# A vision tower's feed-forward product: transposed by the DMA engines or by TensorE

### Which function is being tuned?

```python
h = patchify(x) @ W.T + b                       # 128 images x 196 tokens, 768 -> 256
h = h + attention(layernorm(h))                 # 8 local and 8 global heads, gated
z = layernorm(h)
gate = silu(bitlinear(z, w_gate))               # 256 -> 1024
up = bitlinear(z, w_up)                         # 256 -> 1024
h = h + bitlinear(gate * up, w_down)            # 1024 -> 256

def bitlinear(x, w):                            # both sides quantised
    scale = 127.0 / clip(max(abs(x), axis=-1), 1e-5)
    xq = clip(round(x * scale), -128, 127) / scale
    ws = 1.0 / clip(mean(abs(w)), 1e-5)
    wq = clip(round(w * ws), -1, 1) / ws
    return xq @ wq.T
```

### What was edited?

`turn_prod` is no longer a TensorE step. It is a DMA transpose issued by SyncE from `p16` into a new tile `pti` in SBUF, and `keep_prod_t` converts from there. `quantise` waits for the transfer that read its buffer, in place of the transposes. `low_global` on GpSimd is now called for each half. TensorE now also waits for the upper part of the tokenizer's weights before its first product. The lists of calls of all engines are in another order.

```diff
+        pti = sb("pti", [P, 2, NK, P], I16)
...
+            def turn_prod(t):
+
+                sp.wait_ge(S["p16_ready"], t + 1)
+                free(sp, S["ptt_ready"], t - 1)
+                n = tile_rows(t)
+                sp.dma_start_transpose(pti[:, t % 2, :, 0:n], p16[0:n, t % 2, :]
+                                       ).then_inc(S[f"turned{t % 2}"], 16)
...
-            def turn_prod(t, b):
-
-                pe.wait_ge(S["p16_ready"], t + 1)
-                n = tile_rows(t)
-                o = bank[b][:, :].bitcast(BF16)
-                for k in range(NK):
-                    m = pe.transpose(o[:, k * P:k * P + n], p16[0:n, t % 2, k * P:(k + 1) * P].bitcast(BF16), id_b[0:n, 0:n])
-                m.then_inc(S["pt_ps"], 1)
...
-                free(act, S["pt_ps"], t - 1)
+                free(act, S[f"turned{t % 2}"], 16 * (t // 2))
...
-            def keep_prod_t(t, b):
-
-                dve.wait_ge(S["pt_ps"], t + 1)
+            def keep_prod_t(t):
+
+                dve.wait_ge(S[f"turned{t % 2}"], 16 * (t // 2 + 1))
                 free(dve, S["dn_ps"], t - 1)
                 n = tile_rows(t)
-                dve.tensor_copy(ptt[:, t % 2, :, 0:n],
-                                bank[b][:, :].bitcast(I16).rearrange("p (k c) -> p k c", k=NK)[:, :, 0:n]).then_inc(S["ptt_ready"], 1)
+                dve.tensor_copy(ptt[:, t % 2, :, 0:n], pti[:, t % 2, :, 0:n]).then_inc(S["ptt_ready"], 1)
```

More of the change, by code:

```diff
@@ L543, in embed_high @@
                 for k in range(KP):
+                    if t == 0 and k % (KP // 2) == 0:
+                        pe.wait_ge(S["w_hi_ready"], 1 + k // (KP // 2))
                     mm(o, x_hi[:, t % XB, k, 0:n], w_hi[:, k, :], start=(k == 0), stop=False)
@@ L823, in _ @@
-            compress(1, 1)
-            embed_low(8, 2)
-            project_global(0, 1)
+            turn_ln1(0, 3)
+            turn_ln1(1, 4)
+            setup(5)
+            turn_ln1(2, 6)
+            embed_high(3, 7)
+            embed_low(3, 7)
+            embed_high(4, 0)
+            embed_low(4, 0)
+            turn_ln1(3, 1)
+            weight_total(0, 2)
+            pe.wait_ge(S["ln1t_ready"], 1)
+            turn_ln1(4, 3)
+            pe.wait_ge(S["ln1t_ready"], 2)
+            project_qk(0, 4)
@@ new lines, in _ @@
+            pe.wait_ge(S["bo_ready"], 1)
+            project_qk(1, 5)
+            project_v(0, 6)
+            weight_total(1, 7)
+            compress(0, 0)
+            embed_high(5, 1)
+            embed_low(5, 1)
+            pe.wait_ge(S["scaled"], 1)
+            embed_high(6, 2)
+            pe.wait_ge(S["ln1t_ready"], 5)
+            embed_high(7, 3)
+            embed_low(6, 2)
+            embed_low(7, 3)
+            pe.wait_ge(S["rest_ready"], 1)
+            turn_ln1(5, 4)
+            pe.wait_ge(S["v_ready"], 1)
@@ new lines, in _ @@
+            embed_high(10, 2)
+            pe.wait_ge(S["rest_ready"], 3)
+            project_global_values(0, 6)
+            embed_high(11, 5)
+            pe.wait_ge(S["sh_read"], 1)
+            project_qk(3, 7)
+            pe.wait_ge(S["h_ready"], 9)
+            scores_t(0, 0, 4)
+            embed_low(10, 2)
+            embed_low(11, 5)
+            pe.wait_ge(S["h_ready"], 10)
+            scores_t(0, 1, 3)
+            pe.wait_ge(S["scaled"], 7)
+            scores_t(0, 2, 1)
+            pe.wait_ge(S["gv_ready"], 1)
@@ new lines, in _ @@
+            pe.wait_ge(S["s_read"], 14)
+            score(3, 5, 2)
+            score(4, 0, 3)
+            pe.wait_ge(S["s_read"], 15)
+            turn_ln1(10, 4)
+            pe.wait_ge(S["s_read"], 16)
+            score(4, 1, 5)
+            pe.wait_ge(S["s_read"], 17)
+            score(4, 2, 6)
+            pe.wait_ge(S["s_read"], 18)
+            scores_t(1, 0, 0)
+            pe.wait_ge(S["rest_ready"], 5)
+            score(4, 3, 1)
+            pe.wait_ge(S["ln1t_ready"], 11)
+            scores_t(1, 1, 4)
@@ new lines, in _ @@
+            pe.wait_ge(S["s_read"], 23)
+            turn_shifts(3, 6)
+            pe.wait_ge(S["sh_read"], 3)
+            compress(2, 2)
+            pe.wait_ge(S["s_read"], 24)
+            weigh(1, 0, 1)
+            pe.wait_ge(S["s_read"], 25)
+            scores_t(2, 0, 0)
+            turn_shifts(4, 4)
+            scores_t(2, 1, 5)
+            scores_t(2, 2, 7)
+            pe.wait_ge(S["rest_ready"], 6)
+            scores_t(2, 3, 3)
+            pe.wait_ge(S["sh_read"], 4)
+            scores_t(2, 4, 6)
@@ new lines, in _ @@
+            turn_out(2, 5)
+            pe.wait_ge(S["aot_ready"], 1)
+            turn_heads(1, 3)
+            turn_ln1(13, 7)
+            compress(3, 0)
+            pe.wait_ge(S["exp_ready"], 18)
+            turn_heads(2, 6)
+            pe.wait_ge(S["v_ready"], 3)
+            project_qk(6, 2)
+            project_global(1, 1)
+            pe.wait_ge(S["exp_ready"], 19)
+            project_out(0, 4)
+            project_out(1, 5)
+            project_global_values(1, 3)
+            pe.wait_ge(S["ln1t_ready"], 14)
@@ new lines, in _ @@
+            project_out(2, 7)
+            score(5, 0, 0)
+            score(5, 1, 6)
+            pe.wait_ge(S["rest_ready"], 7)
+            scores_t(3, 3, 2)
+            pe.wait_ge(S["pr_ready"], 1)
+            scores_t(3, 4, 4)
+            pe.wait_ge(S["grest_ready"], 4)
+            scores_t(3, 5, 1)
+            pe.wait_ge(S["pr_ready"], 2)
+            project_qk(7, 5)
+            pe.wait_ge(S["gv_ready"], 2)
+            scores_t(4, 0, 3)
+            pe.wait_ge(S["pr_ready"], 3)
+            scores_t(4, 1, 7)
@@ new lines, in _ @@
+            score(7, 1, 4)
+            pe.wait_ge(S["ao_ready"], 4)
+            score(7, 2, 5)
+            pe.wait_ge(S["ao_ready"], 5)
+            score(7, 3, 6)
+            pe.wait_ge(S["sh_read"], 6)
+            turn_heads(3, 7)
+            pe.wait_ge(S["v_ready"], 4)
+            turn_heads(4, 3)
+            pe.wait_ge(S["s_read"], 33)
+            turn_z(0, 1)
+            pe.wait_ge(S["s_read"], 34)
+            score(7, 4, 0)
+            pe.wait_ge(S["s_read"], 35)
+            score(7, 5, 2)
@@ new lines, in _ @@
+            pe.wait_ge(S["prod_ready"], 1)
+            scores_t(6, 3, 1)
+            pe.wait_ge(S["prod_ready"], 2)
+            weigh(5, 0, 5)
+            pe.wait_ge(S["s_read"], 41)
+            score(8, 3, 4)
+            pe.wait_ge(S["exp_ready"], 35)
+            score(8, 4, 2)
+            weigh(5, 1, 5)
+            pe.wait_ge(S["exp_ready"], 36)
+            score(8, 5, 3)
+            pe.wait_ge(S["exp_ready"], 37)
+            weigh(6, 0, 6)
+            scores_t(7, 0, 1)
+            weigh(6, 1, 6)
@@ new lines, in _ @@
+            pe.wait_ge(S["exp_ready"], 41)
+            scores_t(7, 5, 5)
+            pe.wait_ge(S["s_read"], 45)
+            pe.wait_ge(S["exp_ready"], 42)
+            up(1, 0, 2, 1)
+            pe.wait_ge(S["exp_ready"], 43)
+            score(9, 2, 6)
+            pe.wait_ge(S["s_read"], 46)
+            turn_shifts(8, 3)
+            pe.wait_ge(S["ao_ready"], 6)
+            score(9, 3, 0)
+            pe.wait_ge(S["s_read"], 47)
+            weigh(7, 0, 7)
+            pe.wait_ge(S["exp_ready"], 44)
@@ new lines, in _ @@
+            scores_t(9, 4, 6)
+            pe.wait_ge(S["exp_ready"], 49)
+            scores_t(9, 5, 2)
+            pe.wait_ge(S["pr_ready"], 9)
+            pe.wait_ge(S["exp_ready"], 50)
+            up(3, 0, 7, 0)
+            pe.wait_ge(S["exp_ready"], 51)
+            pe.wait_ge(S["exp_ready"], 52)
+            up(3, 1, 1, 4)
+            pe.wait_ge(S["exp_ready"], 53)
+            weigh(8, 0, 5)
+            pe.wait_ge(S["exp_ready"], 54)
+            turn_ln1(14, 3)
+            weigh(8, 1, 5)
@@ new lines, in _ @@
+            up(7, 1, 4, 5)
+            pe.wait_ge(S["dn_read"], 4)
+            down(4, 3)
+            pe.wait_ge(S["pr_ready"], 12)
+            embed_high(17, 7)
+            pe.wait_ge(S["zt_ready"], 9)
+            turn_ln1(15, 6)
+            pe.wait_ge(S["prod_ready"], 14)
+            embed_high(18, 0)
+            embed_low(17, 7)
+            pe.wait_ge(S["sg_ready"], 15)
+            down(5, 2)
+            embed_low(18, 0)
+            pe.wait_ge(S["sg_ready"], 16)
+            pe.wait_ge(S["dn_read"], 5)
@@ new lines, in _ @@
+            compress(4, 5)
+            pe.wait_ge(S["v_ready"], 5)
+            embed_high(20, 2)
+            embed_low(19, 0)
+            pe.wait_ge(S["dn_read"], 7)
+            project_qk(9, 7)
+            embed_low(20, 2)
+            pe.wait_ge(S["rest_ready"], 9)
+            turn_z(9, 1)
+            pe.wait_ge(S["prod_ready"], 17)
+            down(7, 3)
+            pe.wait_ge(S["prod_ready"], 18)
+            turn_z(10, 6)
+            pe.wait_ge(S["ln1t_ready"], 17)
+            turn_ln1(17, 4)
@@ new lines, in _ @@
+            pe.wait_ge(S["prod_ready"], 25)
+            up(13, 0, 6, 0)
+            pe.wait_ge(S["ot_ready"], 17)
+            turn_shifts(18, 4)
```

(344 more changed lines are left out.)

2886 lines of the change are left out of this document (1235 added, 1651 removed).

### What does the profiler show before the change?

One profiled execution on the slowest core, in us unless ns is written; L12 is line 12 of the kernel. 1 busy time (PEld: TensorE's weight loads), 2 busy tenths in 40 slices (PEclk: granted clock), 3 DMA queues, 4 the chain that ended last, 5 costly groups with the idle time before them and its releaser, 6 DMA issues. The chain is left out here.

```text
span 377.3 us, 9806 instructions; the slowest of 8 cores (367.7 to 377.3 us)
## 1 busy us (share of the span) xinstructions
PE 334.3 (89%) x3448; PEld 262.7 (70%) x3448; DVE 286.2 (76%) x805; ACT 239.3 (63%) x504; POOL 161.1 (43%) x345
## 2 busy tenths in 40 slices
PE   0999989689998999999999899999799998878773
PEld 0999868558876576877886688888587855434452
DVE  3474758819689999888899386546779899999993
ACT  4266412541665888989776477537255799898772
POOL 7078859526226232446557545563320210022222
PEclk9999989968999999999999899999899999989999
DMA  8569963432422320213605540052430000000011
GB/s 191 163 207 318 186 162 85 103 117 67 113 62 68 67 86 3 78 51 91 142 13 136 129 78 17 3 121 57 113 68 4 4 3 0 14 31 30 14 57 50
DMA packets 31427, 31.15 MB, mean 83 GB/s; under 512 B 11170, under 2 KB 27538, under 8 KB 30994
## 3 DMA queue, kind: packets, MB, share of 16 engines
q1 hardware_dynamic: 31378, 30.52, 32.4%
HBM read 15.02 MB, written 3.21 MB: 48 GB/s over the span
## 5 line engine op out<-in xcount | busy, mean ns | idle before, releaser
L2532 DVE TENSOR_REDUCE nmax<-bank 68x2 f32<-68x392 f32 (+2 forms) x104 | 59.3, 591 | 26.2 <-PE bank L641 13.8
L1876 ACT ACTIVATE pt<-bank 128x392 f32<-128x392 f32 (+2 forms) x112 | 48.9, 470 | 33.2 <-PE bank L683 21.6
L767 PE MATMUL bank<-w_up,zt 128*128 128x512 bf16 (+1 forms) x200 | 50.5, 386 | 4.6 <-ACT res L1961 1.8
L544 PE MATMUL bank<-w_hi,x_hi 128*128 128x256 f32 (+1 forms) x150 | 41.8, 311 | 9.5 <-ACT x_hi L1788 9.5
L3270 POOL TENSOR_TENSOR res<-res,h 128x256 f32<-128x256 f32 (+1 forms) x25 | 18.2, 730 | 63.1 <-ACT res L1961 63.1
L547 PE MATMUL bank<-w_lo,x_hi 128*128 128x256 f32 (+1 forms) x150 | 39.6, 297 | 0.0
L1942 ACT ACTIVATE sg<-bank,au 128x512 f32<-128x512 f32 (+1 forms) x50 | 34.0, 690 | 8.7 <-PE bank L767 7.3
L544 PEld LDWEIGHTS bank<-w_hi,x_hi 128*128 128x128 f32 (+1 forms) x150 | 30.3, 202 | 10.4 <-ACT x_hi L1788 9.9
L3191 POOL TENSOR_TENSOR ve<-mv,eps 128x1 f32<-128x1 f32 (+2 forms) x34 | 7.3, 215 | 68.8 <-DVE mv L2615 46.5
L767 PEld LDWEIGHTS bank<-w_up,zt 128*128 128x128 bf16 (+1 forms) x200 | 17.8, 99 | 24.0 <-issue 3.9
L2405 DVE TENSOR_TENSOR prod<-bank,sg 128x512 f32<-128x512 f32 (+1 forms) x50 | 33.1, 681 | 1.1 <-ACT sg L1942 1.0
(11 more groups left out here) (174 smaller groups left out, 922.9 us busy)
## 6 DMA issues: line engine op xcount, KB each, us to landing
xt<-in_x SPq DMA_DIRECT2D x24, 384.0 KB, 4.5
qs<-part SPq DMA_DIRECT2D x48, 98.0 KB, 3.4
ks<-part SPq DMA_DIRECT2D x48, 98.0 KB, 3.4
out<-res SPq DMA_DIRECT2D x24, 128.0 KB, 1.7
gqs<-gpart SPq DMA_DIRECT2D x24, 49.0 KB, 2.5
gks<-gpart SPq DMA_DIRECT2D x24, 49.0 KB, 2.4
prod<-in_ffn_gate SPq DMA_DIRECT2D x1, 1024.0 KB, 9.4
pr_room<-in_ffn_up SPq DMA_DIRECT2D x1, 1024.0 KB, 10.7
```

The lines of the kernel that those rows point to most:

```text
L544: mm(o, x_hi[:, t % XB, k, 0:n], w_hi[:, k, :], start=(k == 0), stop=False)
L767: m = mm(bank[b][0:n, :], zt[:, t % 2, k, 0:n], w_up[:, k, c:c + HALF], start=(k == 0), stop=(k == 1))
L1876: act.activation(dst, src, ACT.Exp, scale=HD ** -0.5).then_inc(S["exp_ready"], 1)
L2532: dve.tensor_reduce(o, i, AX_X, ALU.max, negate=True).then_inc(S["s_read"], 1)
```

### What were the times without the change?

| what | before |
|---|---|
| median time, three executions (us) | 379.46 (379.45 to 382.25) |
| span of the profiled execution, slowest core (us) | 377.3 |
| span of the eight cores (us) | 367.7 to 377.3 |
| TensorE busy (us, share) | 334.3, 89% |
| VectorE busy | 286.2, 76% |
| ScalarE busy | 239.3, 63% |
| GpSimd busy | 161.1, 43% |

### Did it help?

Faster: a run takes 1.2% less time than it did.

| what | before | after |
|---|---|---|
| median time (us), twelve executions each | 379.65 | 375.46 |
| ratio, 95% interval | 1 | 0.988 (0.985 to 0.991) |
| span of the profiled execution, slowest core (us) | 377.3 | 375.9 |
| TensorE busy (us), core 4 | 334.3 | 321.4 |
| VectorE busy (us), core 4 | 286.2 | 287.4 |

The kernel is 1.2% faster. The ratio leaves out one of the twelve executions after, of 401.32 us, in which the cores of one die had a granted clock of 0.80 to 0.85. Core 4 is the slowest core in both profiles, so it can be compared with itself.

A forecast was written before the change was run, and what follows sets the result against it. It took TensorE as the limit until about 320 us and VectorE after. The sum was 379.5 - 6.6 - 1.2 - 1.0 + 3.4 = 374.1 us, with 365 to 389 us for 8 cases in 10.

The forecast's parts named there:

- TensorE's time before 320 us: Removing eight transposes a tile from TensorE, the limit until about 320 us, gives 6.6 us for 11 tiles plus 1.2 us.
- The conversion: The cast stays on VectorE, 9.1 us for 14 tiles; reading from SBUF may be quicker, counted as 1 us.
- The transfer at the end: At the kernel's end the last transfer cannot hide: 4 us in place of 0.6 us of transposes, plus 3.4 us.
- The other transfers hide: Two buffers give each of the 25 transfers, put at 4 us, about two tiles, 2 x 3.4 us, so most hide.
- a few us: The new orders of calls may give or cost this much on top of the sum, which no row shows.
- its strongest way to the other side: Transfers take 8 us, each waiting for the one before; the last twelve tiles follow their pace: 392 us; slower by over 1% 0.28.

### Why was the prediction right in its sum and wrong in its main term?

It forecast 374.1 us, with 0.50 for faster; the time was 375.46 us, 1.2% below before. The total was close, but its terms were not: the gain on TensorE was booked too high, the gain on VectorE too low, and the cost of the last transfer too high. That these errors nearly cancelled is partly luck.

**The main cause.** VectorE's conversion of a tile from int16 to bf16 read PSUM before and reads SBUF after, where it takes 0.44 us in place of 0.67. With this changed in the kernel before (the transposes on TensorE and every engine's list of calls kept, the data left untransposed, and `quantise` made to wait for the conversion), the time was 376.85 us, ratio 0.990 (0.982 to 0.998); the whole change has 0.988 (0.985 to 0.991). VectorE was busy for 28.9 of the 30 us from 320 to 350 us and waited for 0.2 us in them, so its time there is the kernel's time. The whole cost of transposing in the old orders, the lists of calls as they were before, was measured as well: with no transposition at all and ten of TensorE's waits on converted tiles gone they took 373.34 us, ratio 0.982 (0.975 to 0.989). Of that 1.8% the conversion is thus about 1.0%, and the rest, 2.9 us by the ratios and 3.5 us by the medians, is what else the old route held: TensorE's time, a PSUM bank for each tile, and the ten waits. The transfers seem to give back some of it: the new kernel without them, the tile converted untransposed, has 0.983 (0.976 to 0.990) against 0.988.

**TensorE's time before 320 us: 7.8 us forecast, nothing measured in the new orders, about 3.5 us at most in the old.** This is the step that failed. The prediction read TensorE's busy 37.7 of 40 us as the limit and booked 13 tiles of transposes at 0.60 us as gain. With transposes of the same size added to the new kernel for tiles 0 to 11, 7.4 us of work on core 4, the time was 375.23 us, ratio 0.987 (0.983 to 0.991), where the new kernel has 0.988. A busy share of 94% did not mean that each microsecond taken away ends the stretch sooner. The lists are in order, and other engines' results set when TensorE's next call can go; part of the added work filled such a wait, 2.5 us for a converted tile in the new kernel and 0.4 us with the transposes added. In the old orders TensorE's time was not tried by itself. There it can hold a part of the step from the kernel with the conversion alone changed (376.85 us) to the one without any transposition (373.34 us); all four executions of the one are longer than all four of the other.

**The conversion: 1 us forecast, about 3.9 us measured.** The direction was right and the size was off. By the profiles the conversion from SBUF takes 25 x 0.23 = 5.7 us less of VectorE's time, for some 12 of the 25 tiles where VectorE is full; with the conversion alone the time fell by 1.0% of 381.24 us, 3.9 us (interval 0.8 to 7.1). The Trainium skill, VectorE: DVE Perf Modes, section "Why PSUM operands drop a tier", says that VectorE has one read port into PSUM, and that a PSUM operand keeps an operation out of the mode that needs both SBUF read ports. The trace agrees: 669 ns (mean) from PSUM and 417 ns (median) from SBUF for the same 128x1024.

**The transfer at the end: 3.4 us forecast, 2.4 us measured on core 4.** One transfer took 3.1 us to landing (median), not 4. From the end of the last `quantise` to the conversion it was 2.70 us against 1.06, so the transfer itself cost 1.6 us. The other 0.85 us are the last `down`, which took 1.88 us at half clock against 1.03; the clock was not in the forecast. With the last two tiles transposed by TensorE again the time did not fall (ratio 0.991 (0.988 to 0.994) against 0.988): on core 4 their transposes stood behind `down`s at half clock, in the one place in TensorE's list that was tried.

**The other transfers hide: right, but only in the new orders.** Put into the old lists they cost more than the whole gain: 391.57 us, ratio 1.026, with VectorE 17.5 us at wait for them instead of 7.3. How much of that loss is this wait is open, as eleven waits of TensorE that had guarded the transposes' banks stayed, and SyncE's calls behind each transfer stood until its tile was ready. The orders are thus what lets the change through, and not a gain in themselves: without a transposition, old and new orders stand at 0.982 and 0.983, with intervals of 0.7% to either side. The prediction left them out as "a few us", and its strongest way to the other side, transfers of 8 us one behind the other, did not happen.

What stays open: how the 3 to 3.5 us between conversion alone (0.990) and no transposition (0.982) divide; and why the new lists with TensorE's transposes put back took 397.55 us, and 403.62 us with the transposes placed earlier. VectorE waited 23 us for the transposes there. TensorE's time alone does not explain it, as transposes added for 12 or 13 tiles at a time cost nothing; the bank that each tile holds and 22 more waits of TensorE on converted tiles are the candidates, argued and not isolated.

### What carries over to other kernels?

When work moves off one engine, look at what the move does to the others' operands: here 0.23 us a call on the full VectorE was worth about 1% and 7.4 us of work added to the nearly full TensorE cost nothing. Before booking an engine's time as gain, add the same work again and see whether the kernel gets slower; a busy share near 95% does not decide it. A transfer in place of a computation is longer under way, so the lists have to be ordered anew for it: with the same transfers the kernel was 2.6% slower in the old orders and 1.2% faster in the new. That the place of the consumer, later by the transfer's latency, is what counts in them is the likely reading, and was not tried alone.

### What did the runs show of the hardware?

A copy on VectorE between SBUF tiles got much longer beside GpSimd. On core 4 of before, `gpart<-grest` (128x196) took 249 ns at best and 252 in the median, with a mean of 307; in the new orders it runs beside GpSimd's longer instructions and the same calls have a mean of 601 ns:

```profile
L2592 DVE CAST gpart<-grest x8: 249/425/1321, 68.1 to 263.3; 128x196 bf16<-128x196 f32 x8
```

The one slow conversion of after also runs beside GpSimd (timeline, core 4):

```profile
206.09 0.84 POOL L3305 TENSOR_TENSOR part<-rest,zero 128x392 bf16<-128x392 f32 x1
...
206.22 1.00 DVE L2762 CAST ptt<-pti 128x1024 bf16<-128x1024 int16 x1
```

It ended 0.29 us after GpSimd's instruction and took 1.00 us in place of 0.42. This is a part of why VectorE's busy time did not fall with the new orders (286.2 and 287.4 us on core 4) although its conversions fell by 5.7 us: `gpart<-grest` alone grew from 2.1 or 2.2 to 4.5 us on every core, and the rest lies in many small calls that were not followed up. The Trainium skill, SBUF — State Buffer, section "SBUF: two separate sides", says that VectorE in its two-port modes and GpSimd share one pair of ports: whichever starts first holds it for its whole instruction, and the other stands. The trace agrees in its direction: the conversion started 0.13 us behind GpSimd's 0.84 us and ran on for 0.29 us after its end. That is less than the 0.42 us that it takes alone, so this row does not show that it stood the whole time.

TensorE's granted clock followed its load. In the same rounds and the same orders the mean over all cores and executions was 0.978 before, 0.979 with only the conversion changed, and 0.968 with TensorE's transposes left out. The eight cores had 0.968 to 0.991 before, 0.949 to 0.968 after, and 0.958 to 0.976 with transposes added for tiles 12 to 24; what is missing to 1 is time at the lower of its two levels (1.2 GHz). Cores of one execution with the same program differ in both: 367.4 us at 0.968 and 375.9 us at 0.953 after.
